# First layer of an eight-core kernel: loads, order of the products, of the scans and of the low weights changed

**Profile.** The page is one execution under the profiler, slowest core; times in us unless marked ns, Lnnn a source line. Parts: engine busy times, 40 slices in busy tenths (PEclk is TensorE's granted clock), DMA queues, the critical chain, the costliest instruction groups (busy, mean ns, idle before and its releaser), DMA issues. The chain is left out here.

```text
span 1214.5 us, 34404 instructions; the slowest of 8 cores (1186.9 to 1214.5 us)
## 1 busy us (share of the span) xinstructions
PE 1104.5 (91%) x14746; PEld 862.7 (71%) x14746; DVE 829.3 (68%) x1933; ACT 550.3 (45%) x1250; POOL 233.9 (19%) x125
## 2 busy tenths in 40 slices
PE   4999999999999998888888998889998899888988
PEld 3444447788888886877767877677876777666877
DVE  6586574745555447467878678787788876864566
ACT  2554313422231222565656545656455664553352
POOL 2221133313130022001130100401013011022361
PEclk9888888999999998799999999999999999999999
DMA  7800003212012002300010003100031000201430
GB/s 231 259 18 1 1 0 85 96 65 70 1 36 69 1 1 48 107 3 4 3 37 2 4 3 107 37 3 3 4 106 37 3 3 4 107 3 70 156 124 18
DMA packets 21544, 58.52 MB, mean 48 GB/s; under 512 B 2320, under 2 KB 7696, under 8 KB 18320
## 3 DMA queue, kind: packets, MB, share of 16 engines
q1 hardware_dynamic: 21392, 56.33, 14.2%
HBM read 55.80 MB, written 0.52 MB: 46 GB/s over the span
## 5 line engine op out<-in xcount | busy, mean ns | idle before, releaser
L2359 PE MATMUL banks<-x_hi,ups 128*128 128x256 f32 x768 | 175.5, 304 | 5.9 <-PEq L29 2.7
L1947 DVE SCALAR_TENSOR_TENSOR b_conv<-b_raw,b_taps,b_conv 128x256 f32<-128x256 f32 x312 | 146.9, 513 | 36.9 <-ACT b_conv L1630 33.9
L2359 PEld LDWEIGHTS banks<-x_hi,ups 128*128 128x128 f32 x768 | 131.0, 195 | 11.6 <-issue 4.4
L1008 DVE TENSOR_TENSOR f_h<-banks,f_silu 128x512 f32<-128x512 f32 (+1 forms) x48 | 28.6, 600 | 121.1 <-PE banks L1087 96.1
L2359 PE MATMUL banks<-x_lo,ups 128*128 128x256 f32 x384 | 110.2, 287 | 0.0
L1087 PE MATMUL banks<-x_hi,ups 128*128 128x512 f32 (+1 forms) x384 | 104.5, 357 | 4.7 <-PEq L29 2.6
L1087 PEld LDWEIGHTS banks<-x_hi,ups 128*128 128x128 f32 x384 | 68.9, 191 | 15.9 <-issue 4.4
L1701 ACT COPY b_small_X<-banks 128x128 f32<-128x128 f32 x160 | 38.7, 266 | 83.0 <-PE banks L2450 54.5
L2359 PEld LDWEIGHTS banks<-x_lo,ups 128*128 128x128 f32 x384 | 75.1, 196 | 1.7 <-issue 0.7
L558 PE MATMUL banks<-a_xc,a_w_in 128*128 128x512 f32 x144 | 76.1, 699 | 0.0
L1613 ACT COPY b_raw<-banks 128x512 f32<-128x512 f32 x48 | 28.1, 586 | 100.0 <-PE banks L2359 100.0
(11 more groups left out here) (350 smaller groups left out, 2663.4 us busy)
## 6 DMA issues: line engine op xcount, KB each, us to landing
stage<-in_b_qkvz SPq DMA_DIRECT2D x8, 1024.0 KB, 10.6
stage<-in_ffn_gate SPq DMA_DIRECT2D x7, 1024.0 KB, 7.7
stage<-in_ffn_up SPq DMA_DIRECT2D x7, 1024.0 KB, 6.0
stage<-in_ffn_down SPq DMA_DIRECT2D x6, 1024.0 KB, 5.7
b_w_z<-in_b_qkvz SPq DMA_DIRECT2D x8, 512.0 KB, 5.1
b_o_cur<-in_b_out SPq DMA_DIRECT2D x4, 1024.0 KB, 6.5
a_w_in<-in_a_in SPq DMA_DIRECT2D x4, 768.0 KB, 14.1
a_gate<-in_x SPq DMA_DIRECT2D x2, 1024.0 KB, 9.0
```

The costliest lines, as they stand in the source:

```text
L1008: dve.tensor_tensor(h[:, r, :], place(n)[1], silu[:, n % SILUS, :], ALU.mult).then_inc(s_h, 1)
L1947: dve.scalar_tensor_tensor(conv[:, i, b, :], raw[:, i, b, tap:tap + 2 * P], taps[:, HEADS * (q // PAIRS) + b, i, tap:tap + 1], conv[:, i, ...
L2359: mm = pe.matmul(flat(bank[i % 2])[:, 2 * P * b:2 * P * (b + 1)], wt[:, k, b, i * P:(i + 1) * P], xt[:, k, at:at + 2 * P], start=(k == 0 a ...
```

**Starting point.**

| | before |
|---|---|
| median of 3 runs | 1220.29 us |
| lowest, highest | 1218.50 us, 1274.06 us |
| the profiled execution's own time | 1216.28 us |
| its span (slowest core) | 1214.5 us |
| TensorE busy | 1104.5 us (91%) |
| VectorE busy | 829.3 us (68%) |
| ScalarE busy | 550.3 us (45%) |
| GpSimd busy | 233.9 us (19%) |
| granted TensorE clock, slowest core | 0.956 |

**Task.**

```python
x = x + _L0_attn_a_ref(_layernorm(x, axis=-1), ...)       # the change is in here
x = x + _L0_ffn_ref(_layernorm(x, axis=-1), ...)
x = x + _L0_attn_b_ref(_layernorm(x, axis=-1), ...)
x = x + _L0_ffn_ref(_layernorm(x, axis=-1), ...)

# _L0_attn_a_ref: x (2, 1024, 512), 16 heads of 32, 4 taps, chunks of 64
rms = lax.rsqrt(jnp.mean(xf * xf, -1, keepdims=True) + 1e-06)
xn = jnp.clip(norm_scale * xf * rms, -60000.0, 60000.0)
xc = silu(causal_depthwise_conv(xn, conv_w) + conv_b)
dt_raw, v, gate = jnp.split(xc @ in_proj_w.T, 3, axis=-1)
dt = jnp.clip(softplus(dt_raw + dt_bias), 0.001, 2.0)
gate = sigmoid(gate)
v_in = rotated(v) * dt                                    # v*cos and the rotated half times sin
L = jnp.clip(jnp.cumsum(-dt in chunks), -20.0, 0.0)
cum = jnp.cumsum(jnp.exp(-L) * v_in in chunks)
chunk_out = jnp.exp(L) * cum
carries = scan over the 16 chunks
final = chunk_out + carries * jnp.exp(L)
vm = jnp.einsum('bnhd,hm->bnmd', final, head_mix)
return residual + vm * gate @ out_proj_w.T
```

**Modification.**

- Rows are loaded in three pieces instead of two, the identity ahead of them and the column constants behind them under a semaphore of their own. VectorE takes the statistics of the second half before it normalises the first, and convolves two blocks of channels before it normalises the second half; TensorE does two projection steps before the second transposes.
- For channel tile 0 the gate is no longer projected together with dt and v. In every tile the two halves of the gate projection stand before and behind the rotation. ScalarE copies tile 0's v before its softplus.
- The argument of the next tile's softplus is computed in the middle of the scan of the tile before, right after the long second scan.
- GpSimd multiplies exp(sums) by dt, where it multiplied the rotated v by dt.
- The head mix is written to `ps_p`, shared with the rotation; gating moves ahead of the rotated v and the rotation waits for it. The residual rows are done in two halves behind the finals of tiles 1 and 2.
- The low weights are subtracted by VectorE after the last scan, not by GpSimd. The last head mix stands among the output products without filler, and their order changes.

```diff
--- before.py
+++ after.py
@@ -141,6 +141,8 @@
         top = sb("top", [P, 1])
         warm = sb("warm", [P, 2])
         halves_of_rows = [slice(0, SUB // 2), slice(SUB // 2, SUB)]
+        pieces_of_rows = [slice(0, SUB // 4), slice(SUB // 4, SUB // 2), slice(SUB // 2, SUB)]
+        pieces_of_half = [(0, 1), (2,)]
         ps_dt, ps_v, ps_g, ps_p = banks = psum
...
@@ -199,7 +202,7 @@
 
         def out_bank(i):
 
-            tile = (ps_dt, ps_g, ps_p, ps_v)[i // 2]
+            tile = (ps_dt, ps_g, ps_v, ps_p)[i // 2]
...
@@ -207,16 +210,10 @@
         @block.sync
         def _(sp):
             xr = x_in.rearrange("b (s p) d -> b p s d", p=P)
-            parts = [slice(0, SUB // 2), slice(SUB // 2, SUB)]
-
-
-            def load_y(b):
-                for part, done in zip(parts, s_x):
-                    sp.dma_start(y[:, part, :], xr[b, :, part, :]).then_inc(done, 16)
-
-            load_y(0)
-            for tile, src in ((ident, "ident"), (cols, "cols")):
-                sp.dma_start(tile[:], w[src] if src in w else consts[src]).then_inc(s_first, 16)
+            sp.dma_start(ident[:], consts["ident"]).then_inc(s_first, 16)
+            for part, done in zip(pieces_of_rows, s_x):
+                sp.dma_start(y[:, part, :], xr[0, :, part, :]).then_inc(done, 16)
+            sp.dma_start(cols[:], w["cols"] if "cols" in w else consts["cols"]).then_inc(s_col, 16)
...
@@ -261,16 +258,12 @@
                 if n < KD:
                     pool.wait_ge(s_cs[j], 32)
                 pool.wait_ge(s_v, n + 1)
-                pool.wait_ge(s_cum, 3 * n)
+                pool.wait_ge(s_vb, 2 * n)
 
                 pool.tensor_tensor(va[:, :], v[:, :], cos[:, j, :], ALU.mult).then_inc(s_va, 1)
                 pool.wait_ge(s_dt, n + 1)
-                pool.wait_ge(s_vb, 2 * n + 2)
-                pool.tensor_tensor(va[:, :], vb[:, :], dt[:, :], ALU.mult).then_inc(s_va, 1)
-            for q in range(lead_up.PIECES):
-                pool.wait_ge(s_nwh, q + 1)
-                pool.wait_ge(s_vb, 2 * BATCH * KD)
-                pool.tensor_tensor(lead_up.lo[q], lead_up.raw[q], lead_up.hi[q], ALU.subtract).then_inc(s_nwl, 1)
+                pool.wait_ge(s_exps, 2 * n + 1)
+                pool.tensor_tensor(grow[:, :], grow[:, :], dt[:, :], ALU.mult).then_inc(s_va, 1)
...
@@ -296,10 +289,10 @@
                 act.activation(xc[:, k, halves[h]], xc[:, k, halves[h]], ACT.Silu, bias=cols[:, 1, k:k + 1]
                                ).then_inc(s_xc, 1)
 
-            act.wait_ge(s_first, 32)
             act.wait_ge(s_set, 5)
 
             act.activation(warm[:, 1:2], warm[:, 0:1], ACT.Silu).then_inc(s_warm, 1)
+            act.wait_ge(s_col, 16)
             scaled(0, 0)
             scaled(0, 1)
             first_tap(0, 0)
@@ -309,26 +302,40 @@
             first_tap(0, 2)
             first_tap(0, 3)
             silu(0, 0)
-            for k in range(KD):
-                scaled(1, k)
-                if k > 0:
-                    silu(0, k)
+            silu(0, 1)
+            scaled(1, 0)
+            scaled(1, 1)
+            silu(0, 2)
+            scaled(1, 2)
+            scaled(1, 3)
+            silu(0, 3)
             for k in range(KD):
                 first_tap(1, k)
             for k in range(KD):
                 silu(1, k)
+
+            def softplus(n):
+                act.wait_ge(s_arg, n + 1)
+
+                act.activation(ex[:, :], arg[:, :], ACT.Exp).then_inc(s_ex, 1)
+                act.wait_ge(s_ex, 2 * n + 1)
+                act.activation(ex[:, :], ex[:, :], ACT.Ln, bias=1.0).then_inc(s_ex, 1)
+
+            def copy_v(n):
+                act.wait_ge(s_pv, n + 1)
+                act.wait_ge(s_va, 2 * n)
+                act.wait_ge(s_pp, n)
+                act.copy(v[:, :], ps_v[:, :]).then_inc(s_v, 1)
+
             for b in range(BATCH):
                 for j in range(KD):
                     n = b * KD + j
-                    act.wait_ge(s_arg, n + 1)
-
-                    act.activation(ex[:, :], arg[:, :], ACT.Exp).then_inc(s_ex, 1)
-                    act.wait_ge(s_ex, 2 * n + 1)
-                    act.activation(ex[:, :], ex[:, :], ACT.Ln, bias=1.0).then_inc(s_ex, 1)
-                    act.wait_ge(s_pv, n + 1)
-                    act.wait_ge(s_va, 2 * n)
-                    act.wait_ge(s_pp, n)
-                    act.copy(v[:, :], ps_v[:, :]).then_inc(s_v, 1)
+                    if n == 0:
+                        copy_v(n)
+                        softplus(n)
+                    else:
+                        softplus(n)
+                        copy_v(n)
                     act.wait_ge(s_dec, n + 1)
                     act.wait_ge(s_fin, 2 * n)
 
@@ -341,7 +348,7 @@
                     act.wait_ge(s_po, SUB * b)
                     act.activation(gate[:, j, :], ps_g[:, :], ACT.Sigmoid).then_inc(s_sig, 1)
             act.wait_ge(s_next, 16 * lead_up.PIECES)
-            act.wait_ge(s_va, 2 * BATCH * KD)
+            act.wait_ge(s_va, 2 * BATCH * KD - 1)
...
         @block.vector
         def _(dve):
             def statistics(part):
-                dve.wait_ge(s_x[part], 16)
-                for i in range(SUB)[halves_of_rows[part]]:
-                    dve.bn_stats(stats[:, i, :], y[:, i, :]).then_inc(s_ln, 1)
+                for piece in pieces_of_half[part]:
+                    dve.wait_ge(s_x[piece], 16)
+                    for i in range(SUB)[pieces_of_rows[piece]]:
+                        dve.bn_stats(stats[:, i, :], y[:, i, :]).then_inc(s_ln, 1)
...
@@ -385,10 +393,10 @@
                 dve.scalar_tensor_tensor(shift[:, b, :], mean[:, b, :], -1.0, rs[:, b, 0, :], ALU.mult, ALU.mult
                                          ).then_inc(s_side, 1)
 
-            def residual(b):
+            def residual(b, part):
                 dve.wait_ge(s_side, 2 * (b + 1))
                 dve.wait_ge(s_xr, 16 * (b + 1))
-                for i in range(SUB):
+                for i in range(SUB)[halves_of_rows[part]]:
                     dve.tensor_scalar(x[:, i, :], x[:, i, :], grown[:, b, i:i + 1], shift[:, b, i:i + 1],
...
@@ -411,7 +419,7 @@
                 n = b * KD + m
                 dve.wait_ge(s_sig, n + 1)
                 dve.wait_ge(s_pm, n + 1)
-                dve.tensor_tensor(gate[:, m, :], ps_v[:, :], gate[:, m, :], ALU.mult).then_inc(s_gm, 1)
...
+            def argument(n):
+                dve.wait_ge(s_pdt, n + 1)
+                dve.wait_ge(s_ex, 2 * n)
+                dve.tensor_scalar(arg[:, :], ps_dt[:, :], cols[:, 2, n % KD:n % KD + 1], 20.0, ALU.add, ALU.min
+                                  ).then_inc(s_arg, 1)
+
+            def low_weights():
+                for q in range(lead_up.PIECES):
+                    dve.wait_ge(s_nwh, q + 1)
+                    dve.tensor_tensor(lead_up.lo[q], lead_up.raw[q], lead_up.hi[q], ALU.subtract).then_inc(s_nwl, 1)
+
             def scan(b, j):
                 n = b * KD + j
-                dve.wait_ge(s_pdt, n + 1)
-                dve.tensor_scalar(arg[:, :], ps_dt[:, :], cols[:, 2, j:j + 1], 20.0, ALU.add, ALU.min).then_inc(s_arg, 1)
                 if j == 0:
+                    argument(n)
                     residual_terms(b)
-                if j == 1:
-                    residual(b)
                 dve.wait_ge(s_ex, 2 * n + 2)
                 dve.wait_ge(s_va, 2 * n)
...
@@ -477,6 +493,8 @@
                 dve.tensor_reduce(top[:, :], at_first[:, :], AX.X, ALU.add).then_inc(s_cd, 1)
                 dve.wait_ge(s_cd, 5 * n + 4)
                 dve.tensor_scalar(ncd[:, :], cdc[:, :], top[:, 0:1], -20.0, ALU.subtract, ALU.max).then_inc(s_cd, 1)
+                if j > 0:
+                    gated(b, j - 1)
                 dve.wait_ge(s_pp, n + 1)
                 dve.wait_ge(s_cs[j], 32)
 
@@ -484,14 +502,15 @@
                 dve.wait_ge(s_vb, 2 * n + 1)
                 dve.wait_ge(s_va, 2 * n + 1)
                 dve.tensor_tensor(vb[:, :], vb[:, :], va[:, :], ALU.add).then_inc(s_vb, 1)
-                if j > 0:
-                    gated(b, j - 1)
                 dve.wait_ge(s_exps, 2 * n + 2)
                 dve.wait_ge(s_va, 2 * n + 2)
-
-                dve.tensor_tensor(vb[:, :], grow[:, :], va[:, :], ALU.mult).then_inc(s_cum, 1)
+                dve.wait_ge(s_vb, 2 * n + 2)
+
+                dve.tensor_tensor(vb[:, :], grow[:, :], vb[:, :], ALU.mult).then_inc(s_cum, 1)
                 dve.wait_ge(s_cum, 3 * n + 1)
                 dve.tensor_tensor_scan(grow[:, :], within[:, :], vb[:, :], 0.0, ALU.mult, ALU.add).then_inc(s_cum, 1)
+                if j + 1 < KD:
+                    argument(n + 1)
                 dve.wait_ge(s_cum, 3 * n + 2)
                 ends = slice(CH - 1, N, CH)
                 dve.tensor_tensor(seeds[:, :], fade[:, ends], grow[:, ends], ALU.mult).then_inc(s_cum, 1)
@@ -512,21 +531,24 @@
                     dve.wait_ge(s_pm, n - 1)
                 dve.wait_ge(s_fin, 2 * n + 1)
```

(92 more changed lines are left out.)

**After the run.** The edit cost 0.6% of the run time.

| | before | after |
|---|---|---|
| median | 1219.97 us | 1227.18 us |
| lowest, highest | 1218.50 us, 1274.06 us | 1225.67 us, 1303.61 us |
| the profiled execution's own time | 1216.28 us | 1225.67 us |
| its span (slowest core) | 1214.5 us | 1223.9 us |
| TensorE busy | 1104.5 us (91%) | 1110.8 us (91%) |

The changed kernel is slower: 1.006 of the time before, with a 95% interval of 1.0031 to 1.0089, which is about 7 us. The time lies within 2% of the one before and above the forecast range of 1211.5 to 1222 us. The medians are of four runs each, taken side by side; the median before is therefore not the one of the first table. In the run of 1303.61 us cores 4 to 7 stood at a mean clock of 0.81, and the interval is taken without such slow runs.

The account below looks back on a forecast made before the run. The prediction took TensorE to bound the kernel in the first layer. Its terms, 0.5 us at the start plus 3.7 at the end less 1.5 in between, gave about 2.7 us gained: 1217.5 us, range 1211.5 to 1222.

Parts of the forecast that it names:

- The bound and the kind of payment: First layer: TensorE bounds the kernel, without gaps from the second channel tile on; a tile takes 29.4 us, 25.38 of them projections.
- the rotation's wait: Tiles 2 and 3: the rotation waits for gating and misses its slot by up to 1.4 us each; 1.5 us lost in all.
- The tail: After the last scan: low weights on VectorE, last final over 10 us sooner, filler of 3.91 us gone; about 3.7 us gained.
- The front's payment: At the start: later normalising, second transposes and a convolution ending about 1 to 2 us later pay part back; 0.5 us gain.
- passed on to the layers behind: After the first layer: its sum of about 2.7 us gained is passed on to the later layers, giving 1217.5 us.
- The strongest slow way of the forecast: Rotation waits 3 us in each of three later tiles, front loses 2 us: 11 us against 4 won, 1227 us.

**Why the prediction was wrong.**

The forecast was 1217.5 us, 2.7 us faster, from three terms: a front that gains 0.5 us, a tail that gains 3.7 us, and rotations that lose 1.5 us. The changed kernel is about 7 us slower (1227.18 us against 1219.97). That lies above the stated range, 1211.5 to 1222 us, and in the other direction. The main cause is that TensorE now waits 7.9 us in layer A for the gating (VectorE's multiply of the gate by the head mix), ahead of the rotation of v in channel tiles 1, 2 and 3 (4.46, 1.71 and 1.71 us). A second cause, about 5 us, was not in the forecast at all and lies in layer B, which the diff doesn't touch.

The cores don't all run at one clock. Most have one stretch of about 161 us in which TensorE's granted clock is 0.81 of 2.4 GHz, called the 0.81 stretch here; in the kernel before it began at 41 to 63 us on six cores and two had none, after the change it began at 87 to 89 us on all eight. In the kernel before it costs a core 19 us in the first two layers, so times are compared between cores that have it, or between cores that don't.

**The bound and the kind of payment were right.** TensorE bounds layer A, and whatever it waits there is paid. With the waits taken away, by moving the gating ahead of the 16-element scan on VectorE and nothing else, layer A and the feed-forward layer behind it took 466.6 us on cores with the 0.81 stretch, against 474.4 in the changed kernel: 7.8 us less. The stretch lay about 50 us earlier there, but its place matters little: in the kernel before the two layers took 470.8 us on cores that had it from 41 us and 471.3 on cores that had it from 63.

**The step that failed: the rotation's wait, 1.5 us and only in tiles 2 and 3; it measured 7.9 us in three tiles.** It was counted as two waits of up to 1.4 us, 1.5 in all. Three errors lie in it. First, tile 1 was left out, and it waits longest, 4.46 us. Second, only the scan of 16 elements was counted as held by GpSimd. GpSimd's multiply by dt now takes exp(sums) in place of the rotated v and so follows its first multiply at once, and the next VectorE operation, also on 16 elements, is held by it. In the changed kernel the two take 2.17 and 2.25 us, where a third of that size beside no multiply takes 0.18; in the kernel before the second of them took 0.17. Two held operations make 4.1 us on the path to the gating (2.17 + 2.25 less two of 0.18), about as much as the whole wait of tile 1. The prediction named this multiply, but laid no duration for the second operation beside it.

The Trainium skill, "SBUF — State Buffer", section "🔬 SBUF: two separate sides", says that where a VectorE operation needs the port pair it shares with GpSimd (in a 2-port mode, or with two inputs in SBUF, the on-chip memory), whichever of the two starts first gets the pair for its whole instruction and the other blocks. The trace agrees: the held operations end with the GpSimd multiply, within 0.1 us.

Third, the clock of the kernel before was taken over. The 29.4 us of a tile were read from a core at a clock of 0.81. In the changed kernel tile 1 ran at the full clock: a run of 40 projection matmuls ahead of its wait took 17.33 us, the same run ahead of tile 3's wait, at 0.81, 21.18. TensorE so came to its slot earlier while VectorE came no earlier. That the wait grows as TensorE gets faster is plain where the old front (the order of loads, statistics and first projections) was put back: 12.7 us of waits in layer A on cores without the 0.81 stretch, 3.4 us on the cores with it.

**The tail was right: 3.7 us forecast, 3.5 measured.** Low weights on VectorE and the last filler gone, alone on the kernel before, made layer A 3.5 us shorter on cores with the 0.81 stretch (190.3 against 193.8). On cores without it the gain was 8.3 us (166.1 against 174.4); the forecast had no such case.

**The front's payment did not come.** The 0.5 us were a filler of 2.58 us and a gap saved by projecting the gate behind the rotation, less 1 to 2 us for a convolution that ends later because of the new order of loads and statistics. That new order, tried alone on the kernel before, cost nothing and gained about 1.4 us in layer A (173.0 against 174.4 us, both without the stretch). The whole term was not tried alone; the change without its waits gained 4.2 us on cores with the stretch, of which the tail is 3.5, so about 0.7 is left for it.

**What was missed: "passed on to the layers behind".** It was taken for granted that layer B would run as before. It took 663.0 us instead of 657.3. The change removes 91 instructions from TensorE's program ahead of layer B, and with them moves every place where TensorE stops in a run of small products; these places lie a multiple of 256 instructions apart, and code comes in packets of 16.4 KB, so they are read as stops for the next piece of code. One stop moved from one product to the next, GpSimd began a multiply of 4.51 us ahead of a copy of VectorE instead of behind it, and the copy took 4.04 us where two had taken 0.60. From that place to its end the layer is 2.0 us longer; the rest of the difference lies elsewhere in it. With 23 products of filler back at the start of the program, where TensorE waits for rows, the kernel took 1222.23 us against 1226.48 for the changed kernel beside it. Over eight profiled executions, of the kernel before and the changed one among others, 5.2 us divide the 32 cores with the code as before (658.3 us) from the 32 with it shifted by 91 (663.5 us). About 2 of them go with a longer time at half the clock in layer B, by an estimate from these cores, and may or may not come from the stops.

**The sum, mended.** On cores with the 0.81 stretch: 4.2 us gained by the change without its waits (470.8 before, 466.6 with the waits removed), 7.8 lost to the waits, 5.2 lost in layer B, so 8.8 slower by this sum and about 7 measured. Without the second cause the sum gives 3.6 us slower; with the code put back in place 1.005 of the kernel before was measured, 5.5 us, so the direction would have been wrong all the same. The strongest slow way of the forecast, waits of 3 us in three tiles and a front that loses 2 us, put the time at 1227 us, and 1227.18 was measured. It has the right mechanism and nearly the right size in waits (9 against 7.9 us), but that the number fits is luck: its other 2 us did not come, and layer B stood in their place.

**The rival that fell.** It was held that the new front moved the 0.81 stretch and that this was the cost, since after the change it covers 88 to 249 us on all eight cores, and the first feed-forward layer takes 285 us instead of 277. But the stretch costs a core much the same wherever it lies: layer A, of which 42 to 88 us now ran faster, gained while the feed-forward layer lost. With the old front put back the stretch began at 36 to 37 us on four cores and was absent on four, the feed-forward layer took 277 us again, and the kernel still took 1224.17 us. The new front alone, on the kernel before, took 1205.81 us (1194.48 to 1233.97); no core of its profile had the stretch, so this says that the front costs nothing, not what moves the stretch. The slowest core had the stretch both before and after the change.

**What stays open.** Why and when a core gets the stretch at 0.81. In the changed kernel it began 86 to 89 us into the run on 24 of 24 cores, 4 to 6 us after TensorE had come back from the half clock that goes with the wait of 4.46 us. With the old front and waits as long, cores 0, 1, 4 and 5 stood at half the clock after each and had no such stretch ahead of 250 us, so that fall alone doesn't bring it. With gating early and the code put back in place no core had it in the profiled run, and the kernel took 1183.11 us (1180.90 to 1227.49), 0.9728 of the time before. With gating early alone two cores had it. The kernel before had no slowed core in one of 21 runs and took 1195.89 us then, so at an equal clock the gain is about 13 us; whether the rest is the kernel's doing, and whether it would hold on another chip, was not tried.

**What to carry to other kernels.**

An operation of a few elements costs what stands beside it on the engine that shares its port, not what it costs alone: when work is moved onto GpSimd, go along VectorE's order from there to the next thing that the bounding engine waits for, and add a whole GpSimd instruction for each one that could be held. Put the operation that TensorE waits for ahead of the small ones, which here was worth 7.8 us for two lines moved, on cores at 0.81, and more at the full clock. And look at the layers that were not touched: when straight code gets shorter or longer, compare the later layers' lengths before and after, and try the same number of harmless instructions in an idle place before blaming the change itself. Where cores of one run differ in clock, compare core with core and layer with layer; the slowest core alone mixes the change with the clock it happened to have.

**What the runs showed of the hardware.**

- TensorE's stops for code. In layer B, with products of 32x32 in runs of 64, it stopped 0.4 to 1.9 us (once 3.1) at places a multiple of 256 instructions apart. On all cores of nine profiled executions every such stop of over 0.35 us, 524 in all, lies at one remainder of 256, to one instruction, counted from the end of the program, and that remainder moved by 91 and by 56 with the code. That they are stops for code is read from this spacing and from the size of the packets. The Trainium skill, "Advanced Engine Details and Errata", section "ISA Cache", gives a cache line of 16 KB or 256 instructions; the trace agrees, with 16.4 KB for each of the 116 packets. The stops are in the kernel before as well; what changed was on which product they fell, and how many of them showed (5.3 a core against 9.4).
- The 0.81 stretch in the first two layers came by pairs of cores (0 and 1, 2 and 3, 4 and 5, 6 and 7), and lasted about 161 us on each, after which the clock came back while TensorE was still busy all the time (30.00 of 30.00 us at 1.00 in 210 to 240 us before). The Trainium skill, "TensorE: Matmul & The Clock Gate", section "Seeing it yourself", tells of a limit of 13/16 that takes a whole die once three of its cores run dense matmuls and holds while the load lasts. The level agrees (0.81); the pairs, the end under full load and the two kernels without it on any core (1183.11 and 1198.68 us in the profiled run) do not.
- A wait of 4.1 to 4.5 us of a TensorE at the full clock went with 3.4 to 6.8 us at half of it, begun during the wait or about 1 us behind it at most: the four matmuls of the rotation took up to 3.75 us instead of 1.88. The waits of 1.71 us, at 0.81, mostly did not: 2.36 us, the length that 0.81 gives (1.88 / 0.81 = 2.3). On 5 of the 28 cores with such waits the clock did fall to half for 3.4 us behind one of them.
- Two engines hold each other by order of start: VectorE operations on 16 elements took 2.2 to 2.4 us beside a GpSimd multiply of 128x1024 and 0.17 to 0.18 alone, and that multiply took 4.03 us instead of 2.35 when VectorE's long scan had begun 0.41 us ahead of it.
